# Gates and squares in four column bands of the array, weights in pieces behind x, and token rows loaded later, in a mixture-of-experts kernel

**Profiler page.** How to read it: one execution, slowest core, us unless ns; L and a number is a source line. 1 busy time by engine, 2 the same in 40 slices (tenths; PEclk the granted TensorE clock), 3 DMA queues, 4 the chain that set the end, 5 groups by cost and what they waited for, 6 DMA issues and landing times.

```text
span 535.7 us, 12073 instructions
## 1 busy us (share of the span) xinstructions
PE 480.8 (90%) x3905; PEld 457.0 (85%) x3906; DVE 314.6 (59%) x490; ACT 313.2 (58%) x595; POOL 222.7 (42%) x351
## 2 busy tenths in 40 slices
PE   7937499999999999999999999999999999983364
PEld 2217499999999999999999999999999999983353
DVE  3688745477346744764377444853774763434866
ACT  5734664575547755854478446845875754458353
POOL 5000524465445444654345444653544653431300
PEclk9968599999999999999999999999999999996559
DMA  8569608215111241151112311151111137543208
GB/s 274 232 228 310 209 21 311 84 50 195 54 55 39 76 159 44 54 196 49 49 39 78 157 49 49 39 209 46 39 39 39 55 124 239 172 117 98 78 27 288
DMA packets 27872, 62.55 MB, mean 117 GB/s; under 512 B 3024, under 2 KB 19920, under 8 KB 26576
## 3 DMA queue, kind: packets, MB, share of 16 engines
q1 hardware_dynamic: 20384, 42.03, 22.5%
q0 software_dynamic: 6912, 18.88, 11.2%
q10 hardware_dynamic: 560, 1.44, 1.0%
HBM read 44.78 MB, written 13.37 MB: 109 GB/s over the span
## 4 chain that ended last, share of the span: by engine, by line
PE 78%; DVE 8%; DMA 6%; ACT 3%; issue 2%; POOLq 1%; SPq 1%; POOL 0%; DVEq 0%; ACTq 0%
PE bank L1145 19%; PE bank L1149 19%; PE bank L1146 19%; PE bank L1172 6%; PE bank L1173 6%; PE bank L1174 6%; DMA stage<-in_w 3%; PE bank L1157 3%; DVE room L1028 2%; DMA rows<-in_x,take_row 1%; DMA stage<-pair_rows 1%; POOLq L53 1%; SPq L355 1%; ACT stage L654 1%; DMA pair_rows<-y_both,put_now 1%
## 5 line engine op out<-in xcount | busy, mean ns | idle before, releaser
L611 ACT ACTIVATE bank<-bank,packed_sb 128x256 f32<-128x256 f32 x280 | 113.4, 445 | 161.0 <-PE bank L1149 147.8
L1145 PE MATMUL bank<-h1T_rounded,ring 128*128 128x256 f32 x560 | 139.1, 282 | 0.7 <-DVE h1T_rest L928 0.7
L1146 PE MATMUL bank<-h1T_rounded,ring 128*128 128x256 f32 x560 | 138.9, 281 | 0.0
L508 POOL DMA_INDIRECT pair_rows<-y_both,put_now x70 | 90.9, 1299 | 56.4 <-DVE y_both L955 30.9
L928 DVE TENSOR_TENSOR h2T_rest<-bank,h2T_rounded 128x512 fp32r<-128x512 f32 x70 | 47.7, 690 | 103.8 <-ACT h2T_rounded L614 102.9
L1145 PEld LDWEIGHTS bank<-h1T_rounded,ring 128*128 128x128 f32 x560 | 105.5, 188 | 1.3 <-issue 1.1
L1146 PEld LDWEIGHTS bank<-h1T_rounded,ring 128*128 128x128 f32 x560 | 105.3, 188 | 0.0
L1149 PE MATMUL bank<-h1T_rest,ring 128*128 128x256 f32 x560 | 89.3, 282 | 0.0
L492 POOL DMA_INDIRECT rows<-in_x,take_now x72 | 71.3, 990 | 41.2 <-POOL take_now L488 30.2
L1172 PE MATMUL bank<-ring,h2T_rounded 128*128 128x256 f32 (+1 forms) x280 | 83.0, 296 | 4.0 <-issue 4.0
L928 DVE TENSOR_TENSOR h1T_rest<-bank,h1T_rounded 128x512 fp32r<-128x512 f32 x70 | 48.3, 692 | 60.7 <-ACT h1T_rounded L614 60.6
(11 more groups left out here) (217 smaller groups left out, 712.4 us busy)
## 6 DMA issues: line engine op xcount, KB each, us to landing
stage<-in_w SPq DMA_DIRECT2D x8, 2048.0 KB, 7.6
slot<-in_xT SPq DMA_DIRECT2D x8, 512.0 KB, 9.6
ring<-ring SPq DMA_DIRECT2D x1, 4096.0 KB, 17.9
room<-in_x SPq DMA_DIRECT2D x8, 512.0 KB, 11.0
room<-pair_rows SPq DMA_DIRECT2D x4, 1024.0 KB, 5.6
stage<-pair_rows SPq DMA_DIRECT2D x4, 1024.0 KB, 5.4
out<-room SPq DMA_DIRECT2D x8, 512.0 KB, 4.3
rows<-in_x,take_now POOLq DMA_INDIRECT x72, 2.8
```

What stands on the lines that cost most here:

```text
L508: nc.gpsimd.indirect_dma_start(pair_rows, bass.IndirectOffsetOnAxis(ap=put_now[h][:, 0:1].bitcast(U32), axis=0), y[h][:, :], None).then_in ...
L611: last = nc.scalar.activation(part, part, ACT.Relu, bias=bias[:, bass.ds(e * MK + (2 * b + m), 1)])
L1145: PE.matmul(dst, rounded, part, start=(k == 0), stop=False)
L1146: PE.matmul(dst, rest, part, start=False, stop=False)
```

**Old kernel.**

| what | value |
| --- | --- |
| median of three runs | 536.38 us |
| the profiled execution: its own time, its span | 537.73 us, 535.7 us |
| busy PE, DVE, ACT, POOL, share of the span | 90%, 59%, 58%, 42% |
| x feature groups (8 of 512 KB): issue to landing, least / median / most | 3.7 / 9.6 / 12.4 us, issued 1.3 to 5.2 us |
| gathers within the tiles (72): median from issue to landing | 2.8 us |
| copy of the ring's first side to the second (4096 KB) | issued at 32.92 us, 17.9 us to land |
| token rows (8 of 512 KB) | issued from 33.51 us, 11.0 us to land |

**Task.**

```python
def _L0_cond_ref(x, genre_embed, rms_w, wg_W, wg_b, gg_W, gg_b, W1, b1, W2, b2, W3, b3):
    var = jnp.mean(x * x, axis=-1, keepdims=True)
    xn = rms_w * (x * jax.lax.rsqrt(var + EPS))
    gate = xn @ wg_W + wg_b + (genre_embed @ gg_W + gg_b)
    gate_w = jax.nn.softmax(gate, axis=-1)
    topk_w, topk_i = jax.lax.top_k(gate_w, TOP_K)                     # TOP_K = 2
    cw = jnp.sum(jax.nn.one_hot(topk_i, E, dtype=x.dtype) * topk_w[..., None], axis=-2)
    h1 = jax.nn.relu(jnp.einsum('bsh,ehm->bsem', x, W1) + b1)         # 256 -> 512
    h2 = jax.nn.relu(jnp.einsum('bsem,emn->bsen', h1, W2) + b2)       # 512 -> 512
    out_e = jnp.einsum('bsen,enh->bseh', h2, W3) + b3                 # 512 -> 256
    return jnp.einsum('bseh,bse->bsh', out_e, cw)

def _L0_ffn_ref(x, weight, bias):
    w_scale = jnp.mean(jnp.abs(weight))
    q_weight = jnp.sign(weight) * (jnp.abs(weight) > 0.5 * w_scale)
    i_scale = jnp.max(jnp.abs(x)) / 127.0
    q_input = jnp.clip(jnp.round(x / i_scale), -128.0, 127.0)
    return jnp.einsum('bsk,ok->bso', q_input, q_weight) * w_scale * i_scale + bias

x = x + _L0_ffn_ref(_L0_cond_ref(x, cond_256[:, None, :], ...), weight, bias)
```

**Patch.** The weights of the gates are padded to 32 columns. For each group the two contraction blocks of the gates go to column bands 0 and 1 of the array, and the two blocks of squares go, as plain float32, to bands 2 and 3, all into one bank. The turn that follows is a matmul with a matrix that sums the four bands. The addition, rounding and subtraction of squares are gone. A group's turn comes two steps after its gates, not three. The first expert's weights are issued in four pieces behind x, and all their rounding follows the gates. Three of their splits come before the router's chain, the fourth inside it. The token rows are loaded after the second expert and after the rows of four tiles have been gathered; the bias of the first two tiles' rows is added at the end. The pacing tables and one-hot masks move into the first tile, the last table of rows from ScalarE to VectorE, and TensorE gets more filler matmuls.

```diff
-        square_sums = [slots[3][:, (DEEP * HK + n) * TG:(DEEP * HK + n + 1) * TG] for n in range(DEEP)]
-        gateT = [slots[2][0:EX, n * TG:(n + 1) * TG] for n in range(DEEP)]
+        gateT = [slots[2][:, n * TG:(n + 1) * TG] for n in range(DEEP)]
+        STRIP = 32
...
@@ sync (DMA issue)
+            for piece in range(EC):
+                sp.dma_start(raw_chunk(piece), w[:, piece * CH:(piece + 1) * CH]).then_inc(piece_in[piece], 16)
-            load_expert(0, 0)
-            sp.wait_ge(expert_in[0], 16)
-            sp.sem_inc(raw_ready, FILL)
             sp.wait_ge(gateT_turned, NX)
             sp.wait_ge(chunks_done, EC)
             sp.dma_start(ring[:, SLOT:2 * SLOT].bitcast(F32), ring[:, 0:SLOT].bitcast(F32)).then_inc(side_copied, 16)
+            sp.wait_ge(side_copied, 16)
+            sp.sem_inc(raw_ready, FILL)
+            sp.sem_inc(chunks_rounded, EC)
+            sp.sem_inc(chunks_done, EC)
+            sp.wait_ge(put_ready, 1)
+            load_expert(1, 1)
+            sp.wait_ge(expert_in[1], 16)
+            sp.sem_inc(raw_ready, FILL)
+            for h in range(2):
+                sp.wait_ge(gathered[h], 64)
             for g in range(NX):
                 sp.dma_start(x_tok[:, g * GC * H:(g + 1) * GC * H].rearrange("p (c h) -> p c h", c=GC),
                              x[g * TG:(g + 1) * TG, :].rearrange("(c p) h -> p c h", p=P)).then_inc(tok_in, 16)
-            sp.wait_ge(side_copied, 16)
-            sp.sem_inc(chunks_rounded, EC)
-            sp.sem_inc(chunks_done, EC)
-            sp.wait_ge(put_ready, 1)
-            for h in range(2):
-                sp.wait_ge(gathered[h], 32)
-            load_expert(1, 1)
...
@@ gpsimd
+            step(nc.gpsimd.memset(strip_sum[:, :], 0.0))
+            for j in range(P // STRIP):
+                step(nc.gpsimd.affine_select(out=strip_sum[:, :], in_=strip_sum[:, :], compare_op=ALU.not_equal,
+                                             fill=1.0, base=-STRIP * j, pattern=[[-1, EX]], channel_multiplier=1))
+            pool.sem_inc(strips_ready, 1)
...
                     pool.wait_ge(ffn_in, 32)
-                    pool.wait_ge(tok_in, 16 * NX)
                 if not last:
                     gather(tile, n + 2)
-                if n < FULL:
+                if not isinstance(tile, int) and n < FULL:
+                    pool.wait_ge(tok_in, 16 * NX)
                     add_bias(tile, n)
...
                     scatter(tile, n - 1)
+                if last:
+                    for c in range(PEEL):
+                        add_bias(0, c)
...
@@ scalar
             for g in range(NX + 2):
+                if g >= 2:
+                    copy_gates(g - 2)
                 if g < NX:
                     square_group(g)
-                if 1 <= g <= NX:
-                    round_sums(g - 1)
-                if g >= 2:
-                    copy_gates(g - 2)
-                if 5 <= g < 5 + EC:
-                    act.wait_ge(raw_ready, EC)
-                    round_chunk(g - 5, 0)
+            for piece in range(EC):
+                act.wait_ge(piece_in[piece], 16)
+                round_chunk(piece, 0)
...
@@ vector
-            for g in range(NX + 1):
-                if g < NX:
-                    add_squares(g)
-                if g >= 1:
-                    rest_of_sums(g - 1)
-                if g == 2:
-                    batch_gates()
-                elif g == 4:
-                    output_weights()
-                elif g >= 6:
-                    dve.wait_ge(chunks_rounded, g - 5)
-                    split(g - 6, 0)
-            dve.wait_ge(chunks_rounded, EC)
-            split(EC - 1, 0)
+            batch_gates()
+            output_weights()
+            for piece in range(EC - 1):
+                dve.wait_ge(chunks_rounded, piece + 1)
+                split(piece, 0)
...
+            dve.wait_ge(chunks_rounded, EC)
+            split(EC - 1, 0)
             dve.wait_ge(ranks_done, 1)
...
                 if isinstance(tile, int) and n == 0:
                     all_rows()
+                    pace_of_tiles()
+                    V.tensor_tensor(by_ce(is_first[:, :]), e_of, over_e(which[:, 0, :]), ALU.is_equal)
+                    step(V.tensor_tensor(by_ce(is_second[:, :]), e_of, over_e(which[:, 1, :]), ALU.is_equal))
...
-            pace_of_tiles()
+            tiles_of(1)
             V.tensor_tensor(by_ce(prob[:, :]), by_ce(prob[:, :]), over_e(top[:, :]), ALU.subtract
                             ).then_inc(logits_ready, 1)
-            V.tensor_tensor(by_ce(is_first[:, :]), e_of, over_e(which[:, 0, :]), ALU.is_equal)
-            step(V.tensor_tensor(by_ce(is_second[:, :]), e_of, over_e(which[:, 1, :]), ALU.is_equal))
-            tiles_of(1)
+            tiles_of(2)
             features(0, 0)
-            tiles_of(2)
             tiles_of(3)
+            rows_of(3)
...
@@ tensor
+            keep_busy(6)
             pe.wait_ge(wgf_ready, 1)
...
                 for k in range(HK):
-                    PE.matmul(p_gateT[g % DEEP][0:EX, :], wgf[:, k, 0:EX], x_feat[:, k, g * TG:(g + 1) * TG],
-                              start=(k == 0), stop=False)
+                    PE.matmul(p_gateT[g % DEEP][k * STRIP:(k + 1) * STRIP, :], wgf[:, k, :], x_feat[:, k, g * TG:(g + 1) * TG],
+                              start=True, stop=True, tile_position=(0, k * STRIP))
...
             def sums_by_expert(g):
-                pe.wait_ge(sums_ready, g + 1)
-                rounded, rest = sums_split[g % DEEP]
-                PE.matmul(p_gateT[g % DEEP][0:EX, :], ninth[:, :], rounded[:, :], start=False, stop=False)
-                PE.matmul(p_gateT[g % DEEP][0:EX, :], ninth[:, :], rest[:, :], start=False, stop=True
-                          ).then_inc(gateT_done, 1)
+                pe.wait_ge(squares_done, g + 1)
+                for k in range(HK):
+                    strip = HK + k
+                    last = PE.matmul(p_gateT[g % DEEP][strip * STRIP:(strip + 1) * STRIP, :], ninth[:, :],
+                                     squares[g % DEEP][:, k, :], start=True, stop=True, tile_position=(0, strip * STRIP))
+                last.then_inc(gateT_done, 1)
...
-                    last = PE.transpose(p_gate[:, at:at + EX], gateT[g % DEEP][:, c * P:(c + 1) * P], ident[0:EX, 0:EX])
+                    last = PE.matmul(p_gate[:, at:at + EX], gateT[g % DEEP][:, c * P:(c + 1) * P], strip_sum[:, :],
+                                     start=True, stop=True)
...
-                if g >= 3:
-                    gates_by_token(g - 3)
+                if g >= 2:
+                    gates_by_token(g - 2)
...
             tables(0)
+            keep_busy(5)
             tables(1)
+            keep_busy(6)
...
-            def transpose_rows(tile, n):
+            def transpose_rows(tile, n, busy=0):
                 for h in range(2):
+                    if h and busy:
+                        keep_busy(busy, p_l3)
...
-            transpose_rows(0, 0)
+            transpose_rows(0, 0, 4)
+            keep_busy(8, p_l3)
+            pe.wait_ge(extra_ready, 1)
             turns(pe, turn)
```

More of the change, by code:

```diff
@@ L120, in moe_ffn @@
         h2T = [sb(f"h2T_{n}", [P, MK * TW], F32R) for n in ("rounded", "rest")]
-        sums_split = [[t[:, n * TG:(n + 1) * TG] for n in range(2)] for t in h1T + h2T]
         small = sb("small", [P, 21 * C])
@@ L155, in moe_ffn @@
         batch_col = gate_in[0:NB, P // 2:P // 2 + C]
-        wgf = gate_in[:, HK * 2 * E:HK * 4 * E].rearrange("p (k e) -> p k e", k=HK)
-        ninth = sb("ninth", [P, EX], F32R)
+        wgf = gate_in[:, P:P + HK * STRIP].rearrange("p (k e) -> p k e", k=HK)
+        ninth = sb("ninth", [P, STRIP])
+        strip_sum = sb("strip_sum", [P, EX])
         gb = y[0][0:NB, 4 * E:5 * E]
@@ L160, in moe_ffn @@
         gb_col = is_first_sb[0:NB, :]
-        ninth_f = small[:, 12 * C:12 * C + EX]
         mean_sq = small[:, 13 * C:14 * C]
@@ L238, in moe_ffn @@
         tok_in = sem("tok_in")
-        squares_done, squares_added = sem("squares_done"), sem("squares_added")
-        sums_rounded, sums_ready = sem("sums_rounded"), sem("sums_ready")
+        squares_done, strips_ready = sem("squares_done"), sem("strips_ready")
         gateT_done, gateT_copied, gateT_turned = sem("gateT_done"), sem("gateT_copied"), sem("gateT_turned")
@@ L243, in moe_ffn @@
         side_copied = sem("side_copied")
+        piece_in = [sem(f"piece_in{n}") for n in range(EC)]
         expert_in = [sem(f"expert_in{n}") for n in range(2)]
@@ L369, in _ @@
                              x[g * TG:(g + 1) * TG, :].rearrange("(c p) h -> p c h", p=P)).then_inc(tok_in, 16)
-            sp.wait_ge(side_copied, 16)
-            sp.sem_inc(chunks_rounded, EC)
-            sp.sem_inc(chunks_done, EC)
-            sp.wait_ge(put_ready, 1)
-            for h in range(2):
-                sp.wait_ge(gathered[h], 32)
-            load_expert(1, 1)
-            sp.wait_ge(expert_in[1], 16)
-            sp.sem_inc(raw_ready, FILL)
```

(66 more changed lines are left out.)

**Outcome.** Change in run time: +1.6%.

The kernel takes 545.35 us (median of four executions, 545.11 to 545.64) where the kernel before took 536.8 us: a ratio of 1.0159, 95% interval 1.0139 to 1.0178. It is slower by 8.5 us; 527.6 us was predicted.

The account below looks back on a forecast made before the run. The start of the program was taken as the bound: when the first tile's matmuls begin and at what clock. Terms: 5.5 - 0.7 + 2.5 + 2 - 0.5 = 8.8 us saved, so 527.6 us, range 520.5 to 536.5.

Parts of the forecast that it names:

- The terms behind the router's start: After the router's start: fourth split costs 0.7 us, first gather saves 2.5, first layer 2, held scatter loses 0.5.
- the first term: Gate stage up to the router's start: router at about 27 us instead of 33.08, taken as 5.5 us saved.
- Bands overlap: Gate stage: if the four bands overlap, x limits and gates are turned at about 22 us; overlap may be partial.
- the strongest way to slower: Gate stage: bands run one after another, eight groups end near 42 us, kernel about 542 us; chance of slower 0.14.
- The first gather: First tile's row gather: 5.62 us against a median of 2.8 without the token rows beside it, 2.5 us saved.
- The first layer: First tile's first layer, at a granted clock of 0.61: added filler matmuls should win 2 us.
- The fourth split: First expert's weights, fourth split now inside the router: costs about 0.7 us.
- The held scatter: GpSimd's scatter at the third tile, held by token rows loaded later: 0.5 us lost.

**Why the prediction was wrong.**

**Main cause of the measured outcome.** The gate stage lost TensorE's clock. In the measured kernel the granted clock fell to 0.50 between 12 and 13 us, after two waits for x of 0.98 and 1.52 us, and did not come back before the stage ended, though TensorE was busy throughout: a group took 3.67 us and the router started at 39.75 us. In an execution of the same gate code that kept the clock at 1.00 a group took 1.99 us and the router started at 29.22 us. That is 10.5 us for the clock alone, more than the 8.5 us by which the kernel is slower. With filler matmuls in three early steps, where the waits for x lie, the clock stayed at 1.00, the router started at 31.39 us and the kernel took 536.26 us. The Trainium skill (TensorE: Matmul & The Clock Gate, "HAM oscillation — how this bites in real kernels") describes a kernel whose clock fell at waits for DMA between short bursts of matmuls; the waits of that kernel were longer than these, so the trace agrees only as far as the order of events goes, with 0.50 behind the waits of 0.98 and 1.52 us.

The clock is not the whole miss, which is 17.75 us (545.35 against 527.6). When the changed kernel ran again unaltered, its six executions with a high mean clock took 535.82 to 539.23 us beside 536.71 us before, where 8.8 us were to be gained. The terms behind the router's start were to bring 3.3 us together and cost 1.3.

**The step that failed** is the first term, 5.5 us saved up to the router's start. It took the stage before, at a clock of 0.98, as the clock of the stage after, and asked only how far the column bands overlap. Work was taken away from TensorE while x arrived as before, so the engine was busy for 4.49 us of the seven from 5 to 12 us where it had been busy for 6.03, and the clock was no longer a given (it was 5.08 us in the execution that kept it). The measured term is 6.7 us lost. With the clock kept the term would have been 3.9 us saved (29.22 against 33.08 us), still less than 5.5: I let x's arrival set the end, with the gates turned near 22 us, but a turn of eight passes costs 1.06 us where four transposes took 0.41, so in the execution that kept the clock TensorE is busy without a break from 10.3 to 26 us.

**Bands overlap.** The prediction left this open and named the opposite as the strongest way to slower, with the gates of all groups done near 42 us and the kernel at about 542 us. At full clock both gate blocks and both blocks of squares of a step are through in about 1.05 us, the time of the two gate blocks alone at the loop's start. So the time came out near that figure by luck, through a mechanism that was not named. The Trainium skill (TensorEngine Tiling (Array Packing), "Key Properties") says that tiles operate independently; the trace agrees, with eight passes in 1.05 us.

**The first gather** was to be 2.5 us shorter without the token rows. It was not, for the ring copy moved next to it: the fourth split of the first expert's weights, now inside the router, releases the copy at 49.55 us instead of 32.92, and it takes 18.5 us, to 68.05; the rows landed at 68.23. From the index to the first layer the kernel needed 11.1 us where it had needed 9.9: 0.3 us of the difference lie in the gather, 0.9 in the new filler matmuls between the rows' landing and the first layer, a price that the prediction left out. With the copy held back until the rows had landed, the gather took 3.3 us instead of 5.2, so the term's mechanism was contention, as said, but with a rival transfer that the change itself moved there. With the old gate stage put back and all else changed, the kernel still took 540.23 us against 537.16.

**The first layer** was to gain 2 us by its clock; from its first matmul to the second layer's it went from 7.8 to 5.4 us, at a clock of 1.00 instead of 0.61. Less the 0.9 us of fillers ahead of it that leaves 1.5 us; that the fillers raised the clock was not isolated. **The fourth split**, moved into the router, was to cost 0.7 us; with all that moved there the router became 0.5 us longer. **The held scatter** (GpSimd waits for the later token rows ahead of it) was forecast at 0.5 us; TensorE's waits behind it are 1.5 and 0.5 us, and they vanish when the scatter goes ahead of the wait.

The parts add up: router's start, router, index to first layer and first layer make 6.7 + 0.5 + 1.2 - 2.4 = 6.0, which is the 5.9 us at the second layer of the first tile, and 2.0 behind it make 7.9 against 7.6 us between the spans.

**What stays open.** What tips the clock in one execution and not in the next was not isolated beyond the filled waits. The profiled execution that kept it had waits for x of 0.86 and 1.05 us, the measured one that lost it 0.98 and 1.52, and the unaltered kernel's second profile, which lost it too, 0.54 and 1.76; three executions are no rule. The ten executions with early fillers all show a high mean clock, but on the same chip so did eight of ten without them. Why a gather lands only behind the copy beside it was not tested either.

**What to carry to other kernels.**

A faster stage that is fed by DMA can leave TensorE waiting, and its clock has to be part of the sum: ask what the engine does in the new gaps, and forecast two times, one with the clock and one without. When a transfer is moved away from a critical one, look which other transfer the same edit moves in. Filler matmuls ahead of a stage lie in its chain of waits, so set their own time against what the clock gives back. If executions of one kernel spread by 16 us, compare granted clocks before explaining a difference by the edit: the move of one wait on GpSimd looked like 10 us and was mostly a clock that happened to be kept.

**What was unexpected of the hardware.**

A PE row that reads 100% busy from 13 to 33 us stood at a clock of 0.50 all that time, in a loop that, entered at 1.00, kept 1.00 from 13 to 25 us. Identical code fell on either side: by their mean clock, six of twelve executions of the changed kernel lost it, two of ten with only the later wait moved, none of ten with the early waits filled. And a 4 MB copy within SBUF held up the indirect gather beside it until the copy itself was over: the first tile's took 5.2 us instead of 3.3, and the second tile's 13.80 us when the copy was moved next to that.
